# Recommender tower: one more feature looked up by one-hot products, tables and weights laid out by partition

## The edit

- Feature 21 (a table of 1250 rows, 10 chunks) joins feature 24 as the fourth hot pair: 8 hot features, 18 gathered ones. The fourth pair's one-hot matrices are 516 columns wide instead of 264.
- The host lays out the hot tables by partition (row k, chunk after chunk), likewise the weights of the pairs (with their zero rows, so that the memset goes), W_top2, and the two biases with W_top3 in one tensor. Each is one transfer with a long run per partition (a table is still two: partitions 0 to 111, and the rest).
- The ids of the first pair come in two transfers, the first hot pair's ahead of the tables. The dense features come in two transfers.
- Staging places of the tables, and where the first pair's splits stand in the orders of ScalarE and VectorE, are moved. In the first pair VectorE makes the next pair's second one-hot batch after the copies of the second tile's Gram products instead of before.

```diff
-HOT_PAIRS = ((9, 15), (18, 22), (23, 25), (24,))
-COLD_GROUPS = ((1, 2, 3, 4), (5, 6, 7, 8), (10, 11, 12, 13), (14, 19, 20, 21), (16, 17, 26))
+HOT_PAIRS = ((9, 15), (18, 22), (23, 25), (21, 24))
+COLD_GROUPS = ((1, 2, 3, 4), (5, 6, 7, 8), (10, 11, 12, 13), (14, 19, 20), (16, 17, 26))
...
         weight_loads = [
-            (w2[:, :].rearrange("p (c n) -> p c n", c=C1), io["W_top2"].rearrange("(c p) n -> p c n", p=P)),
-            (w3[:, :], io["W_top3"].rearrange("(c p) o -> p (c o)", p=P)),
-            (b1[:, :], io["b_top1"].rearrange("(c p) -> p c", p=P)),
-            (b2[:, :], io["b_top2"].rearrange("(c p) -> p c", p=P)),
+            (0, vectors[:, :], io["vectors"][:, :]),
+            (0, w1d[:, :], w1[0:D, :]),
+            (0, h1[:, :], w1[D + PAIRS:, :]),
+            (3, w1z[:, :], io["W1_pairs"][:, :]),
+            (4, w2[:, :], io["W2"][:, :]),
+            (HOT, dense[:, EARLY * P:], io["dense_by_tile"][:, EARLY * P:]),
         ]
-
-
-        for f0, width, g0, n, c, row in pieces:
-            for f in range(f0, f0 + width):
-                g = max(g0, f + 1)
-                if g < g0 + n:
-                    first = D + f * (NF - 1) - f * (f - 1) // 2 + g - f - 1
-                    at = row + (g - g0) * width + f - f0
-                    weight_loads.append((w1z[at:row + n * width:width, c * N1:(c + 1) * N1],
-                                         w1[first:first + g0 + n - g, :]))
-
-        weight_loads += [(w1ab[:, 0:N1], w1[0:D, :]), (w1ab[:, N1:], w1[D + PAIRS:, :])]
...
-            load_hot_ids(sp, 0)
+            load_hot_ids(sp, 0, 0, ids_at[1], first_hot_ids_loaded)
             for s, f in enumerate(hot):
-                rows_by_chunk = io[f"tbl_{f - 1}"].rearrange("(c k) d -> k c d", k=K)
 
                 for k0, k1 in ((0, 112), (112, K)):
-                    sp.dma_start(staged[s][k0:k1].rearrange("k (c d) -> k c d", d=D), rows_by_chunk[k0:k1]) \
-                      .then_inc(table_loaded[s], 16)
+                    sp.dma_start(staged[s][k0:k1], io[f"tbl_{f - 1}"][k0:k1, :]).then_inc(table_loaded[s], 16)
+                if s == 1:
+                    load_hot_ids(sp, 0, ids_at[1], ids_at[-1], hot_ids_loaded)
                 if s == 3:
-                    sp.dma_start(ids[:, 2 * FIELDS:], ids_by_tile[:, 2 * FIELDS:]).then_inc(ids_loaded, 16)
-                    sp.dma_start(dense[:, :], io["dense_by_tile"][:, :]).then_inc(dense_loaded, 16)
-
-            sp.wait_ge(w1z_zeroed, 1)
-            with nc.allow_non_contiguous_dma(reason="biases and W_top3: a few words per partition, once"):
-                for i, (dst, src) in enumerate(weight_loads):
-                    if i == len(weight_loads) - 2:
-                        sp.wait_ge(split, HOT)
-                    sp.dma_start(dst, src).then_inc(weights_loaded, 16)
+                    sp.dma_start(dense[:, 0:EARLY * P], io["dense_by_tile"][:, 0:EARLY * P]) \
+                      .then_inc(dense_loaded, 16)
+            sp.dma_start(ids[:, 2 * FIELDS:], ids_by_tile[:, 2 * FIELDS:]).then_inc(ids_loaded, 16)
+            for tables, dst, src in weight_loads:
+                if tables:
+                    sp.wait_ge(split, tables)
+                sp.dma_start(dst, src).then_inc(weights_loaded, 16)
...
-            dve.memset(w1z[:, :], 0.0).then_inc(w1z_zeroed, 1)
...
                 dve.wait_ge(ids_loaded, 16)
-                next_ids_and_tiles(0)
+                next_rows(0, 0)
+                copy_grams(0, 0)
+                make_onehot(1, 0)
+                next_rows(1, 0)
+                copy_grams(1, 1)
                 dve.wait_ge(weights_loaded, 16 * len(weight_loads))
-                dve.tensor_tensor(w1d[:, :], w1ab[:, 0:N1], w1ab[:, N1:], ALU.add).then_inc(w1d_ready, 1)
+                dve.tensor_tensor(w1d[:, :], w1d[:, :], h1[:, :], ALU.add).then_inc(w1d_ready, 1)
+                make_onehot(1, 1)
...
-                        for s in range(4):
+                        for s in range(6):
                             split_step(s)
                         act.wait_ge(dense_loaded, 16)
...
-                            if isinstance(k, int) and k == 0 and i + 2 < NH:
-                                for f in HOT_PAIRS[i + 2]:
-                                    split_step(hot.index(f))
+                            if isinstance(k, int) and k == 0 and i == 0:
+                                for s in range(6, HOT):
+                                    split_step(s)
...
+    for name in hot_tables:
+        a = np.asarray(inputs[name])
+        assert a.shape[0] % K == 0 and a.shape[0] <= 1250
+        laid_out[name] = a.reshape(-1, K, d).transpose(1, 0, 2).reshape(K, -1)
```

More of the change, by code:

```diff
@@ L1 @@
 from contextlib import ExitStack
-from itertools import accumulate
+from itertools import accumulate, combinations
 import numpy as np
@@ L21, in row_width, with pair_pieces @@
     return -(-len(pair) * 2 * P // ROWS // 4) * 4
+def pair_pieces(NF):
+    pieces, c, row = [], 0, 0
+    zrows = []
+    W = 3
+    for f in range(0, NF - 1, W):
+        width = min(W, NF - 1 - f)
+        g = f + 1
+        while g < NF:
+            n = min(NF - g, (P - row) // width)
+            if n == 0:
+                zrows.append(row)
+                c, row = c + 1, 0
+                continue
+            pieces.append((f, width, g, n, c, row))
+            g, row = g + n, row + n * width
+    zrows.append(row)
+    return pieces, zrows
 def build(nc, io):
@@ L30, in build @@
     FIELDS = io["ids"].shape[1]
-    N1, N2 = io["W_top2"].shape
+    N1 = io["W_top1"].shape[1]
+    N2 = io["W2"].shape[1] * P // N1
     TILES = B // P
@@ L38, in build @@
     assert TILES % 2 == 0 and TILES >= 6 and D == P
+    EARLY = 6
     hot = [f for pair in HOT_PAIRS for f in pair]
@@ L44, in build @@
     assert sorted(hot + cold) == list(range(1, NF))
-    rows_of = {f: io[f"tbl_{f - 1}"].shape[0] for f in hot}
-    chunks_of = {f: -(-n // K) for f, n in rows_of.items()}
-    assert all(n % K == 0 and n <= 1250 for n in rows_of.values())
+    chunks_of = {f: io[f"tbl_{f - 1}"].shape[1] // D for f in hot}
     HOT, NH, NC = len(hot), len(HOT_PAIRS), len(COLD_GROUPS)
@@ L83, in build @@
     assert NH % 2 == 0
[L85 to L99, removed]
+    pieces, zrows = pair_pieces(NF)
     ZC = len(zrows)
@@ L132, in build @@
         ident = sb("ident", [P, P])
-        stage = sb("stage", [P, CHMAX * D])
         parts = [sb(f"table_part{i}", [K, TABLE], fp32r) for i in range(2)]
@@ L136, in build @@
         row_of32 = sb("row_of32", [P, CHMAX])
-        hot_ids = sb("hot_ids", [K, ids_at[-1]], i32)
+        hot_ids = sb("hot_ids", [P, ids_at[-1]], i32)
         onehot = [sb(f"onehot{v}", [K, max(chunks[i] * wide[i] for i in range(v, NH, 2))], fp32r) for v in range(2)]
@@ L142, in build @@
         z = [sb(f"z{u}", [P, ZC * P]) for u in range(2)]
-        w1ab = sb("w1ab", [P, 2 * N1])
         w1d = sb("w1d", [P, N1])
@@ L146, in build @@
         w2 = sb("w2", [P, C1 * N2])
-        w3 = sb("w3", [P, C2])
-        b1 = sb("b1", [P, C1])
-        b2 = sb("b2", [P, C2])
+        vectors = sb("vectors", [P, C2 + C1 + C2])
+        w3, b1, b2 = vectors[:, 0:C2], vectors[:, C2:C2 + C1], vectors[:, C2 + C1:]
         h1 = sb("h1", [P, C1 * P])
@@ L172, in build @@
         w1d_ready = sem("w1d_ready")
-        w1z_zeroed = sem("w1z_zeroed")
         idx_staged = sem("idx_staged")
         dense_placed = sem("dense_placed")
+        first_hot_ids_loaded = sem("first_hot_ids_loaded")
         hot_ids_loaded = sem("hot_ids_loaded")
@@ L236, in table_of @@
             return tensor[:, table_at[hot[s]]:table_at[hot[s]] + chunks_of[hot[s]] * D]
-        staged = [rows[1][0:K, s * CHMAX * D:s * CHMAX * D + chunks_of[hot[s]] * D] for s in range(2)]
-        room = [(w1ab, 2 * N1), (dots, (NF - 1) * P), (stage, CHMAX * D)]
-        for f in hot[2:]:
+        staged, at = [], 0
+        for s, f in enumerate(hot):
             n = chunks_of[f] * D
[L244 to L247, removed]
+            if s in (2, 4, 7):
+                at = 0
+            home = (rows[1], rows[1], w1z, w2, dots, dots, dots, dense[:, EARLY * P:])[s]
+            at = 0 if s == 3 else at
+            staged.append(home[0:K, at:at + n])
+            at += n
         def last_h1p(c):
@@ L254, in last_h2p, with load_hot_ids @@
             return (h2p, h1p)[c][:, 0:P]
-        def load_hot_ids(eng, k):
-            eng.dma_start(hot_ids[:, :], io["hot_ids"][bass.ds(k, 1), :].partition_broadcast(K)) \
-               .then_inc(hot_ids_loaded, 16)
+        def load_hot_ids(eng, k, first, last, loaded):
+            eng.dma_start(hot_ids[:, first:last], io["hot_ids"][bass.ds(k, 1), first:last].partition_broadcast(P)) \
+               .then_inc(loaded, 16)
         def pack_piece(eng, u, piece, done):
@@ L307, in pair @@
                         sp.wait_ge(onehot_ready[v], NH // 2 * (k + 1))
-                    load_hot_ids(sp, k + 1)
```

(35 more changed lines are left out.)

## The computation

```python
# ids (2048, 26); tbl_f: (125000 | 12500 | 1250 | 1000 rows, 128) float32; dense (2048, 128)
e = jnp.stack([tbl_0[ids[:, 0]], ..., tbl_25[ids[:, 25]]], axis=1)      # (2048, 26, 128)
sd = jnp.einsum('bfd,bd->bf', e, dense)
ss = jnp.einsum('bfd,bgd->bfg', e, e)
iu, ju = jnp.triu_indices(26, k=1)
h = jnp.concatenate([dense, sd, ss[:, iu, ju], dense], axis=1)           # (2048, 607)
h = jnp.maximum(h @ W_top1 + b_top1, 0.0)                                # 607 -> 512
h = jnp.maximum(h @ W_top2 + b_top2, 0.0)                                # 512 -> 256
y = h @ W_top3                                                           # 256 -> 1
```

## The kernel as it stood

| | before |
|---|---|
| time, median of 3 | 436.18 us (434.47 to 437.59) |
| profiled execution: its own time | 437.97 us |
| profiled execution: span | 436.1 us |
| TensorE matmul busy (share of span) | 369.5 us (85%) |
| GpSimd busy | 294.5 us (68%) |
| VectorE busy | 267.6 us (61%) |
| ScalarE busy | 208.2 us (48%) |
| mean granted TensorE clock | 0.964 |
| gathers (L328) | 304; 291.9 us busy, 104.1 us idle just before them, 89.9 us of it "issue" |
| one-hot products (L579) | 928 |
| TensorE busy, clock, in 70 to 80 us | 0.67 us of 10, 0.67 |
| TensorE busy, clock, in 140 to 180 us | 38.55 us of 40, 1.00 |
| GB/s moved in 0 to 10, 10 to 20, 20 to 30, 30 to 40 us | 149, 230, 290, 164 |

### Its profile

The page is one execution under the profiler, slowest core; times in us unless marked ns, Lnnn a source line. Parts: engine busy times, 40 slices in busy tenths (PEclk is TensorE's granted clock), DMA queues, the critical chain, the costliest instruction groups (busy, mean ns, idle before and its releaser), DMA issues.

```text
span 436.1 us, 8279 instructions
## 1 busy us (share of the span) xinstructions
PE 369.5 (85%) x3058; PEld 358.4 (82%) x3058; DVE 267.6 (61%) x498; ACT 208.2 (48%) x386; POOL 294.5 (68%) x314
## 2 busy tenths in 40 slices
PE   0185864479999999899989999999989998999797
PEld 0185764479988999899989998899889998999697
DVE  2789135736397818962696549682887179644153
ACT  0452571133574357445564367335835465445640
POOL 5787777575577777777777777777777777773010
PEclk9996996589999999999999999999999999999999
DMA  6894263122222252224222232225222522221000
GB/s 161 242 275 113 80 168 91 39 72 66 94 65 56 72 138 58 62 71 114 73 72 66 87 104 71 55 69 134 65 56 71 127 68 63 71 58 32 19 11 9
DMA packets 29012, 37.27 MB, mean 85 GB/s; under 512 B 8527, under 2 KB 22399, under 8 KB 28870
## 3 DMA queue, kind: packets, MB, share of 16 engines
q0 software_dynamic: 9824, 19.97, 19.1%
q1 hardware_dynamic: 18999, 17.05, 13.2%
q10 hardware_dynamic: 174, 0.07, 0.1%
HBM read 33.96 MB, written 0.01 MB: 78 GB/s over the span
## 4 chain that ended last, share of the span: by engine, by line
PE 55%; DVE 21%; SPq 12%; issue 5%; ACT 3%; DMA 3%; DVEq 0%
PE tp L579 23%; PE gp L609 17%; DVE onehot L381 15%; SPq L295 6%; SPq L284 6%; PE h1p L621 5%; PE h2p L631 4%; DVE dots L350 3%; DMA hot_ids<-in_hot_ids 3%; ACT feats L490 3%; PE tp L590 3%; PE h1p L619 2%; DVE h L401 1%; PE gp L712 1%; DVE h2w L405 0%
## 5 line engine op out<-in xcount | busy, mean ns | idle before, releaser
L328 POOL DMA_INDIRECT rows<-in_tbl,idx x304 | 291.9, 960 | 104.1 <-issue 89.9
L381 DVE TENSOR_SCALAR onehot<-hot_ids,row_of 125x516 fp32r<-125x516 int32 (+1 forms) x272 | 159.3, 659 | 41.3 <-PE tp L579 20.9
L609 PE MATMUL gp<-feats 128*123 128x104 f32 x1024 | 125.8, 280 | 27.5 <-DVE dots L350 16.9
L579 PE MATMUL tp<-onehot,table_part 125*128 125x256 f32 x928 | 124.2, 293 | 28.6 <-DVE table_part L431 19.9
L490 ACT ACTIVATE feats<-tp 128x256 f32<-128x256 f32 (+2 forms) x176 | 102.8, 727 | 90.4 <-PE tp L579 86.0
L609 PEld LDWEIGHTS gp<-feats 128*123 128x123 f32 x1024 | 119.5, 195 | 31.9 <-DVE dots L350 18.6
L579 PEld LDWEIGHTS tp<-onehot,table_part 125*128 125x128 f32 x928 | 117.9, 198 | 30.1 <-issue 24.3
L490 ACT ACTIVATE dots<-gp 27x208 f32<-27x208 f32 x128 | 76.1, 595 | 101.0 <-PE gp L609 99.7
L350 DVE COPY dots<-gp 27x208 f32<-27x208 f32 x128 | 73.9, 578 | 66.4 <-PE gp L609 64.4
L590 PE MATMUL tp<-ident,rows 128*128 128x128 f32 x304 | 46.5, 275 | 6.5 <-ACT feats L490 5.7
L621 PE MATMUL h1p<-z,w1z 126*128 126x128 f32 x360 | 50.0, 274 | 0.0
(11 more groups left out here) (39 smaller groups left out, 55.3 us busy)
## 6 DMA issues: line engine op xcount, KB each, us to landing
hot_ids<-in_hot_ids SPq DMA_DIRECT2D x8, 890.6 KB
rows<-in_tbl,idx POOLq DMA_INDIRECT x304
dots<-in_tbl SPq DMA_DIRECT2D x3, 448.0 KB
dense<-in_dense_by_tile SPq DMA_DIRECT2D x1, 1024.0 KB, 9.0
rows<-in_tbl SPq DMA_DIRECT2D x2, 448.0 KB
z<-dots SPq DMA_DIRECT2D x16, 39.0 KB
stage<-in_tbl SPq DMA_DIRECT2D x1, 560.0 KB
w<-in_W_top SPq DMA_DIRECT2D x1, 512.0 KB
```

The lines of the kernel that those rows point to most:

```text
L328: pool.indirect_dma_start(rows[u][:, row_at[f] * D:(row_at[f] + 1) * D], None, io[f"tbl_{f - 1}"][:, :], bass.IndirectOffsetOnAxis(idx[u][ ...
L381: made = dve.tensor_scalar(to, found, row_of32[0:K, c:c + 1], None, ALU.is_equal)
L579: last = pe.matmul(tp[b][:, m * 2 * P:(m + 1) * 2 * P], part[:, rows_at:rows_at + D], onehot[v][:, hots:hots + 2 * P], start=c == 0 and n ...
L609: last = pe.matmul(gp[h % 2][0:P - PAD + NF, c * P:c * P + PER * (NF - 1)], feats[u][:, b * PAD:(b + PER - 1) * PAD + NF], batch[:, b:b + ...
```

## Forecast, written ahead of the run

Past the opening, TensorE with the VectorE and ScalarE steps woven into its order was taken as the bound. 436.2 - 24 (opening) + 19.5 (seven pairs) = 431.7, less a little lower clock: 431 us, 8 in 10 between 424 and 439.

## Measured

The kernel now needs 2.1% more time.

The changed kernel took 445.63 us against 436.0 us (each a median of 4 executions): 1.0214 times the time before, 95% interval 1.0169 to 1.026. It is slower, by about 2%: the whole interval lies above 1, and whether it is a little more or less than 2% stays open.

A forecast was written before the change was run, and what follows sets the result against it.

The forecast's parts named there:

- a pair grows by 2.8 us, seven by 19.5 us: Behind the opening: 20 more one-hot products, a stall and a wider copy, less two transposes, lengthen each pair of batch tiles.
- The stall before it: In each pair, the fourth product group waits 0.3 us for its one-hot batch, which grows to about 6.7 us.
- ScalarE's wider copy: In each pair, ScalarE's copy gets wider with the eighth feature, adding 0.2 us.
- two transposes that go: In each pair, TensorE saves two transposes of the feature no longer gathered, 0.11 us each.
- the fewer gathers buy nothing directly: Past the opening, no gather stands in the chain of a pair, so removing gathers gives no direct gain.
- the opening gets shorter: Opening: few large transfers start one-hots near 5 us, next ids arrive near 47, and the moved batch frees Gram copies.
- the second pair starting at 66 us, 25 us earlier: End of the opening: second pair's products start near 66 us instead of 90.7; about 1 us lost to late one-hots.
- the gathers at 54 us: Opening: the second tile's gathers, at unchanged pace, end near 54 us, and its Gram products follow.
- VectorE's steps done near 38 us: Opening: with the first one-hot starting near 5 us, VectorE's steps for the first pair end near 38 us.
- the forecast's 11 us for these products and their copies: Opening: second tile's Gram products and copies run from the gathers' end near 54 us until about 65 us.
- 0.7 us of clock that did not come: Opening: a little of the lower clock should go too, taking the sum from 431.7 to 431 us.
- The other side named in the forecast: Full DMA engines delay ids and gathers, second pair near 78 us, one-hot stall a microsecond: 447 us; slower by over 1%: 0.15.

## Review

### Why the prediction was wrong

**The main cause.** The kernel is slower because the eighth one-hot feature puts 20 more products into TensorE's chain in every pair of tiles, and takes away only gathers that nothing waited for. With that feature undone and all layouts and the new order kept the kernel took 419.4 us, 0.9565 times the time before, against 445.6 us for the whole change. The feature cost 26.4 us of span, 21.9 of them in the seven pairs behind the opening; the layouts and the new order gave 18.5 us. With only the feature's 20 products left out from the second pair on, and its one-hots kept, the kernel took 427.4 us (one run).

**That a pair grows by 2.8 us, seven by 19.5 us: right in kind, too small.** A pair grew from 46.83 to 50.08 us. The fourth group of one-hot products went from 2.49 to 5.00 us, as forecast. The stall before it was forecast at 0.3 us and was 0.32 us. What was mis-sized is small: the forecast added 0.2 us for ScalarE's wider copy and took off 0.22 us for two transposes that go. The stretch from the fourth products to the Gram products, where ScalarE's copies are waited for, grew by 0.33 us, and the rest of the pair by 0.09 us, so that the 0.22 us shows nowhere. With feature 21's products left out from the second pair on, and all one-hots kept, the pair fell to 47.68 us; with the one-hots of that batch cut from 516 to 264 columns and all products kept it fell only to 49.59 us. Behind the second pair's start the kernel took 22.0 us longer, 2.5 us more than forecast.

**That the fewer gathers buy nothing directly: right.** GpSimd's wait for its next indices in 80 to 400 us grew from 12.0 to 31.5 us.

**That the opening gets shorter because the second pair's ids come early and the moved one-hot batch no longer blocks the Gram copies: right in kind.** The ids left at 41.8 us and landed 5.8 us later, at 47.6; near 47 was forecast. The second tile's Gram products started at 63.9 us before and 64.3 us after, and the second pair's products followed 26.8 us and 12.3 us later.

**The step that failed: the second pair starting at 66 us, 25 us earlier.** It began at 76.6 us, 14.1 us earlier than before. The forecast had the second tile's Gram products follow the gathers at 54 us, with VectorE's steps done near 38 us, and 12 us from there to the second pair. The 36 gathers of the first pair did end at 54.6 us, and the last stretch took 12.3 us. But the Gram products started at 64.3 us, 10.3 us late. Three things make this up:

- The path through the first tile, which the forecast left out. After VectorE's last one-hot batch came the fourth group of products, ScalarE's `feats` copies, the first tile's Gram products, their copies, and 3.63 us of `feats` copies for the second tile: 22.6 us in all, from 41.7 to 64.3 us. So ScalarE released the second tile's Gram products, and not a gather. It had done so in the kernel before, at 63.9 us. Even from 38 us, and at full clock, this path ends only near 59 us, 5 us after the forecast's 54; this part is read from the chain of waits, and no run isolates it. Only with seven hot features, where the first tile's Gram products started at 43.7 us instead of 51.0, did TensorE wait 3.54 us for a gather there.
- The tables' landing, up to 3.7 us, of which a run shows 2.9. The transfers leave the queue quickly now: four with 512-byte pieces took 11.09 us of SyncE's queue before, four long ones 1.72 us after, in these timeline lines of the two kernels.

```profile
1.62 11.09 SPq L284 DMA_DIRECT2D rows<-in_tbl  x4
```

```profile
1.67 1.72 SPq L280 DMA_DIRECT2D rows<-in_tbl  x4
```

  The Trainium skill, page "DMA: Bandwidth & Descriptors", section "Why a DMA increments its semaphore by 16 and not by 1", says that one descriptor moves one contiguous run; the fewer and longer runs here, and 11,390 packets of this kind of queue where there were 18,999, agree. But the bytes still had to come: from 10 to 30 us the DMA engines were full (mean share 1.04, 278 and 269 GB/s), the fifth table was split only from 22.2 us and the sixth from 24.7 us, and VectorE's last one-hot batch of the first pair ended at 41.7 us, not 38. Without the loads of tables 5 to 8 it ended at 38.8 us and the second pair started 3.0 us earlier (one run); the other 0.8 us no run explains.
- TensorE's clock. After several waits of the opening TensorE ran partly at the lower of its two levels (1.2 GHz, against 2.4). Stretches of the kernel after (us; per engine busy us and count; granted clock; DMA share; GB/s):

```profile
20.00:27.00 7.00, 0.00 (x0) 0.00 (x0) 3.83 (x5) 3.33 (x5) 5.78 (x5) 0.68 1.04 269
27.00:34.00 7.00, 6.92 (x36) 6.82 (x36) 7.00 (x11) 3.86 (x4) 5.47 (x6) 0.59 1.03 345
...
58.00:64.00 6.00, 2.65 (x20) 1.79 (x18) 5.83 (x10) 5.79 (x10) 4.48 (x6) 0.96 0.26 66
64.00:74.00 10.00, 9.71 (x63) 9.74 (x64) 4.26 (x8) 3.81 (x7) 7.56 (x9) 0.68 0.25 61
```

  TensorE was idle from 20 to 27 us and more than half idle from 58 to 64 us, and the clock was 0.59 and 0.68 in the stretches behind. On the path that made the fourth product group of the first pair 6.5 us instead of 5.0: 1.5 us of the 10.3. It also made the second tile's Gram products 10.0 us instead of 7.1. These 2.9 us lie behind 64.3 us, in a stretch that took about as long as forecast, because the forecast's 11 us for these products and their copies left room for them; they cost time, but are no part of the miss. The kernel before had such stretches too (0.67 in 70 to 80 us), and the forecast even counted on less of it. The Trainium skill, page "TensorE: Matmul & The Clock Gate", section "What's actually happening", says that the throttled state is the default and activity releases it; the run in which TensorE did dummy products in the first pair's waits agrees: these two groups took 5.01 and 7.10 us, and the kernel 442.5 us instead of 445.6.

Landing 3.7 us, clock 1.5 us and the path left out 5.1 us make the 10.3 us; 0.3 us more came behind. Sum: about 10 us too little gained in the opening (14.1 against 24), 2.5 us too much paid behind it, and 0.7 us of clock that did not come make 13 us, from 431 to 444, which is the growth of the profiled spans (7.9 us) put on 436.2. The medians grew by 9.6 us; the profiled execution before was itself 2 us above its median.

**The other side named in the forecast,** 447 us, was near in number, and was given too small a chance. It had full DMA engines and a second pair at 78 us, which was nearer the truth than 66 us. But its mechanism fits only in part: no late gather or late ids held TensorE there, and the one-hot stall was 0.32 us, not a microsecond. That it came within 2 us is in part luck.

### What to carry to other kernels

Moving a feature from an engine with slack to the one whose chain sets the end cost its full time in every iteration here: 20 products, 2.5 us a pair, against gathers that no one waited for. Two changes in one step hide each other: here 18.5 us gained and 26.4 us lost look like 2% slower, and one run with half of it undone says which half to keep. In an opening that waits for loads, follow every path to the step that you time, not only the one that you expect to be last: here the trace before already showed ScalarE, not a gather, releasing the second tile's Gram products at 63.9 us. Put the matmuls at the pace of the opening's own rows (clock included), and the loads at the bytes they move, not at the queue's time to issue them.

### What the runs showed that I had not expected

- A chain's share is not a price. VectorE's share of the chain went from 21% to 39%, with 11.28 us of one-hots per pair in it, but 3.5 us less of them per pair gave back only 0.49 us: TensorE's own path beside it was as long to within half a microsecond.
- The earlier first one-hots, by 7.2 us, brought nothing to the second tile's Gram products, which started at 63.9 us before and 64.3 us after. All of the opening's gain came from ending the wait for ids and one-hots behind them. With seven hot features they started at 60.5 us, so that the eighth feature had used up what the earlier start gave.
- The low clock behind the opening's waits is worth about 1% here: keeping TensorE busy with useless products took the ratio from 1.0214 to 1.0111 (medians 445.6 and 442.5 us; intervals of the ratios 1.0169 to 1.026 and 1.0058 to 1.0165).
- Back to back, GpSimd issued a gather every 1.25 us in all these kernels, but for a few in the opening that took up to 3.0 us, and TensorE could use the rows only some us later: with seven hot features the last gather of the first pair was issued by 56.2 us, and the transposes that wait for its rows started at 58.5 us.
